# Two-layer graph network on one core: lags and order of the stages in the node loop of layer 0

### What does this kernel compute?

```python
h = jnp.maximum(_layernorm(x, axis=-1), 0.0)
bases = jnp.einsum('nc,bcd->nbd', h, bases_W).reshape(n, BASES * HEAD_D)
w = h @ comb_W + comb_b
w = jax.nn.softmax(w.reshape(n, HEADS, BASES * N_AGG), axis=-1)
# a node's own share (symadd over its loop), with the mixing weights w:
z = jnp.einsum('nhba,nbad->nhd', w, aggs).reshape(n, OUT_C)
x = x + z + bias
```

### Which lines change?

Only the order and the lags of the stages change, and `statistics` is cut in two halves of 4 tiles each. Softmax (`highest`, `shift`, `exponent`) goes from lag 1 to 2, products, lone, sums and weigh from 2 to 3, `scale_sources` from 1 to 2, `normalise` from lag 0 at the end of ScalarE's list to lag 1 at its head, and the stores of sources and weights follow one round later. VectorE's list now begins with the products; TensorE's sums stand between turns and project.

```diff
-            skewed(sp, GM, (load, 0), (store_sources, 2), (store_weights, 3), (store_x1, 4), peel=2, width=4)
+            skewed(sp, GM, (load, 0), (store_sources, 3), (store_weights, 4), (store_x1, 4), peel=2, width=4)
...
-            skewed(pool, GM, (pick, 2), (scales, 0), (add_lone, 2), (weigh, 2), (scale_sources, 1), width=4)
+            skewed(pool, GM, (add_lone, 3), (weigh, 3), (scale_sources, 2), (pick, 2), (scales, 0), width=4)
...
-            skewed(act, GM, (columns, 1), (copy_sums, 3), (copy_bases, 1), (put_x1, 3), (exponent, 1), (normalise, 0), width=4)
+            skewed(act, GM, (normalise, 1), (columns, 1), (copy_sums, 3), (exponent, 2), (copy_bases, 1), (put_x1, 3), width=4)
...
-            def statistics(g, slot, turn):
+            def first_statistics(g, slot, turn):
                 v.wait_ge(s_rows[slot], 32 * (turn + 1))
                 if after(g, 1):
                     v.wait_ge(s_spread, g)
-                for j in range(T2):
+                for j in range(TILES):
+                    v.bn_stats(stats[:, j, :], rows[:, slot, j, :])
+
+            def last_statistics(g, slot, turn):
+                for j in range(TILES, T2):
                     last = v.bn_stats(stats[:, j, :], rows[:, slot, j, :])
                 last.then_inc(s_moment, 1)
...
-            skewed(v, GM, (statistics, 0), (weight_sums, 2), (sums, 0), (highest_first, 1), (means, 0), (shift_first, 1), (variances, 0),
-                   (highest_second, 1), (shift_second, 1), (products, 2), width=4)
+            skewed(v, GM, (products, 3), (highest_first, 2), (highest_second, 2), (shift_first, 2), (shift_second, 2), (first_statistics, 0),
+                   (weight_sums, 2), (last_statistics, 0), (sums, 0), (means, 0), (variances, 0), width=4)
...
-            skewed(pe, GM, (turns, 1), (project, 1), (back, 3), (add_first, 2), (add_second, 2), width=4)
+            skewed(pe, GM, (turns, 1), (add_first, 3), (add_second, 3), (project, 1), (back, 3), width=4)
```

### Where does the old version spend its time?

The page is one execution under the profiler, slowest core; times in us unless marked ns, Lnnn a source line. Parts: engine busy times, 40 slices in busy tenths (PEclk is TensorE's granted clock), DMA queues, the critical chain, the costliest instruction groups (busy, mean ns, idle before and its releaser), DMA issues. The chain is left out here.

```text
span 7280.9 us, 132657 instructions
## 1 busy us (share of the span) xinstructions
PE 5933.1 (81%) x34252; PEld 4382.3 (60%) x34252; DVE 6175.9 (85%) x19145; ACT 3266.3 (45%) x7159; POOL 4955.6 (68%) x5304
## 2 busy tenths in 40 slices
PE   7688888887888888876777777776799999999999
PEld 3477777776777777763444444443566666666666
DVE  8788888887888787867888888876999999999998
ACT  0255555553222222223444344443466666666665
POOL 0266666667777777766777777775666666666665
PEclk9799999998888888885666666666899999999999
DMA  0155555554333433321112222221222222222221
GB/s 4 54 187 187 187 187 184 187 184 160 113 119 117 122 119 123 121 82 49 51 53 54 55 56 56 56 56 46 63 73 73 73 70 73 73 71 72 73 73 58
DMA packets 564823, 694.73 MB, mean 95 GB/s; under 512 B 124095, under 2 KB 328038, under 8 KB 564714
## 3 DMA queue, kind: packets, MB, share of 16 engines
q1 hardware_dynamic: 483178, 529.13, 22.6%
q0 software_dynamic: 81536, 164.42, 7.9%
HBM read 348.94 MB, written 359.88 MB: 97 GB/s over the span
## 5 line engine op out<-in xcount | busy, mean ns | idle before, releaser
L938 DVE TENSOR_TENSOR e_prod<-e_target,e_ps_aggs 128x2048 f32<-128x2048 f32 x392 | 870.1, 2281 | 286.2 <-PE e_ps_sum L1008 286.2
L1121 POOL DMA_INDIRECT e_rows<-x,index x784 | 780.9, 996 | 240.2 <-issue 239.6
L1008 PE MATMUL e_ps_sum<-ident,e_prod 128*128 128x128 f32 x6272 | 873.7, 303 | 0.0
L1748 PEld LDWEIGHTS n_ps_y<-n_w,n_hidden 128*128 128x128 f32 x6272 | 776.6, 191 | 140.9 <-issue 95.6
L1748 PE MATMUL n_ps_y<-n_w,n_hidden 128*128 128x128 f32 x6272 | 846.2, 281 | 0.0
L1008 PEld LDWEIGHTS e_ps_sum<-ident,e_prod 128*128 128x128 f32 x6272 | 842.6, 161 | 0.0
L1743 PE MATMUL n_ps_hid<-n_x3T,n_w 128*128 128x512 f32 x1568 | 791.0, 607 | 0.4 <-ACT n_x3T L1531 0.4
L1477 POOL TENSOR_TENSOR n_scales<-n_spreads,n_half 128x8 f32<-128x8 f32 x196 | 320.6, 1636 | 663.4 <-DVE n_spreads L1645 663.4
L1549 ACT ACTIVATE n_normed<-n_rectified,n_shift,n_scales 128x128 f32<-128x128 f32 x784 | 323.0, 482 | 503.8 <-POOL n_shift L1479 503.8
L1537 ACT ACTIVATE n_hidden<-n_ps_hid,n_b 128x512 f32<-128x512 f32 x784 | 511.6, 676 | 56.4 <-PE n_ps_hid L1743 56.4
L873 POOL DMA_INDIRECT x<-e_outrow,index x392 | 446.1, 1138 | 127.0 <-issue 118.2
(11 more groups left out here) (271 smaller groups left out, 16259.2 us busy)
## 6 DMA issues: line engine op xcount, KB each, us to landing
sources<-tb_source SPq DMA_DIRECT2D x196, 256.0 KB, 2.2
targets<-tb_weight SPq DMA_DIRECT2D x196, 256.0 KB, 2.8
targets<-tb_x SPq DMA_DIRECT2D x196, 256.0 KB, 3.1
x<-tb_x SPq DMA_DIRECT2D x196, 256.0 KB, 3.3
e_same<-same SPq DMA_DIRECT2D x196, 256.0 KB, 3.2
attended<-e_zeros SPq DMA_DIRECT2D x98, 512.0 KB
n_rows<-x SPq DMA_DIRECT2D x196, 256.0 KB, 2.6
n_attended<-attended SPq DMA_DIRECT2D x196, 256.0 KB, 2.8
```

Source lines behind the costliest of these rows:

```text
L938: v.tensor_tensor(prod[:, j, :, :].rearrange("p k (h d) -> p k h d", h=HEADS0), target[:, slot, j, 0:C].rearrange("p (h k o) -> p k h o", ...
L1008: last = pe.matmul(into, prod[:, j, k, :], ident[:, :], start=False, stop=(k == MIX - 1), is_transpose=True)
L1121: pool.indirect_dma_start(rows[:, slot, k, :], None, dram["x1"], bass.IndirectOffsetOnAxis(ap=column_of(keep, GE, k // TILES, g, k % TILES ...
L1748: last = pe.matmul(p_y[slot % 2][:, j, :], hidden[:, k, j * P:(j + 1) * P], w2[:, k, :], start=False, stop=(k == CH - 1 and j == TILES - 1))
```

### How fast was the old version?

| | |
|---|---|
| median of 3 runs | 7278.66 us (7277.0 to 7280.6) |
| profiled execution, its time | 7282.18 us |
| its span | 7280.9 us |
| TensorE matmuls busy | 5933.1 us, 81% |
| VectorE busy | 6175.9 us, 85% |
| ScalarE busy | 3266.3 us, 45% |
| GpSimd busy | 4955.6 us, 68% |

### Faster or slower?

Slower: a run takes 6.1% more time than it did.

The changed kernel takes 7722.65 us (median of 4 runs, 7709.95 to 7727.97) against 7279.23 us: ratio 1.0607, 95% interval 1.0589 to 1.0625, or 443 us slower. The forecast said slower, but 7495 us with at most 7555: the way was right, the size was half.

A forecast was written before the change was run, and what follows sets the result against it. The prediction took a node-stage round of 13.85 us, with TensorE working almost throughout, as the bound; 2.37 + 0.78 - 0.95 = +2.20 us, 98 times, is +216 us: 7495 us, range 7440 to 7555.

The forecast's parts named there:

- the chain through x1 and normalise: TensorE after the second back: waits for second x1 (0.63), first half of normalise (1.59), handoff (0.15), 2.37 us a round.
- the forecast's whole sum: Node stage, per round: 2.37 pause + 0.78 longer second-turn wait - 0.95 wait for base removed = +2.20 us.
- where the change put normalise: ScalarE: normalise, 3.18 us running under the sums before, claimed to be newly behind put_x1, with TensorE's turns needing it.
- The second circle: Exponent behind copy_sums delays scales through weight sums, picked and selfs; a loop of nearly equal length, adding some tenths us.
- matmuls at their old durations: TensorE's second turn: wait 1.56 us instead of 0.78, reckoned with the first turn still at 0.63.
- The other side: Engines run far enough apart that normalise is ready before back ends; only 0.95 goes: 7186 us; chance of faster 0.09.

### Why the forecast had the way right and the size wrong

**The main cause.** The new orders close two circles through ScalarE, and VectorE, which was to profit, ends up waiting. (A circle is a loop of waits through several engines that each round must run once.) In the first, TensorE runs the turns directly behind back, which turns the sums back, while ScalarE must copy the second result of back (x1) and do half of normalise in between. In the second, ScalarE does the exponent of the softmax only behind the copies of the sums; VectorE's weight sums and statistics and GpSimd's selfs and scales follow it, and the next round's normalise, turns and sums need them. The pause of 3.07 us that they leave TensorE in each round lowers its clock as well, to 0.50 of full speed behind it. After the change the two are nearly equally long, and the second ends last by 0.74 us: that long normalise waits for its shift after x1 is done. The proof is the kernel with the same deeper lags of softmax and products and the same list of VectorE in which both circles are open (back and x1 one round later, exponent and normalise earlier on ScalarE): 7157 us, 0.982 of the time before, against 7723 for the change. With exponent alone moved from there behind x1 and the copies of the sums, it took 8060 us.

**Right: the chain through x1 and normalise.** The prediction said that TensorE would stand still after back for x1 and the first half of normalise, 2.37 us, where normalise used to run under the sums. With the exponent ahead of the sums' copies, which takes the other circle out, this wait measured 2.24 us, and the kernel still took 7586 us. With 14 transposes of no use in the pause besides, the rounds that ran at a granted clock of 1.00 took 15.79 us, 1.94 more than the 13.85 before; the forecast's whole sum was 2.20.

**Slightly wrong: where the change put normalise.** I wrote that the change puts normalise behind x1 on ScalarE. Lag 0 at the end of a list and lag 1 at its head are the same place, so normalise stood behind x1 before, too. New was that TensorE's sums no longer stand between back and the turns. The same holds for the exponent, which the prediction saw newly behind the copies of the sums: it stood behind them before, too. But then TensorE formed the sums one step ahead of their copies (lags 2 and 3), and they lay ready, as the trace of the kernel before shows (the last group of sums, then the copies, without a wait):

```profile
1505.71 0.60 PE L763 MATMUL tb_ps_sum<-ident,tb_prod 128*128 128x128 f32 x4
1508.68 1.26 ACT L599 ACTIVATE tb_sumT<-tb_ps_sum,tb_b_out 128x512 f32<-128x512 f32 x2
```

Now both have lag 3, the second copy waits 1.73 us for its sums, and exponent behind it. Exponent itself lost its step ahead of the weight sums in the same way (lags 1 and 2, now both 2): they waited 6.65 us for it.

**Too small: the second circle.** The prediction gave it "some tenths". It is 0.74 us of wait in the round as traced, but it was worth more: with the exponent moved ahead the kernel gained 136 us, 1.4 us a round; the granted clock rose with it, from 0.82 to 0.86. And it isn't only a top-up: with the sums put ahead of the turns, so that they could fill the pause, the kernel still took 7691 us, because base, which the sums need, comes from GpSimd behind the same scales and arrived 3.70 us late.

**The step that failed: matmuls at their old durations.** The sum has no term for the clock: it left turns (0.63 us each) and sums as they were in a round in which TensorE hardly paused, and its granted clock was 1.00. After the change it idles 3.07 us in each round, the granted clock falls to 0.50, which is 1.2 GHz instead of 2.4, and the turns take 1.1 us and the sums 5.72 us. With 18 useless transposes in the pause the sums took 4.46 us, and the kernel 7567 us: the clock's price is at least 155 us, for that run was granted 0.96 and not 1.00. The Trainium skill says the same in "TensorE: Matmul & The Clock Gate", Part 1: the idle state is the slow one, and activity releases it. The trace agrees: 0.50 behind the pause, 0.97 behind the turns and the first sums.

**The sum mended.** I forecast 2.20 us a round, and 4.49 were measured as the mean of all rounds. Rounds at the full clock give the parts: 13.85 us before; 15.79 with the chain alone; 16.57 with the shift's wait as well (the changed kernel with 18 transposes in the pause). So the chain costs 1.94, the second circle 0.78, and the clock the rest: the mean round after the change is 18.64, 2.07 longer than 16.57, while the mean before, 14.15, had lost 0.30 that way already (one of its rounds in seven or eight took 15.6 us at a granted clock of 0.89), which leaves 1.77. Together that is 4.49. By this reckoning the step that the sum left out, the clock, is nearly as large as the chain. In the round shown, one of the shorter, it appears as sums of 5.72 us instead of 4.46 and 0.88 instead of 0.46 from the second turn to the sums.

**The other side.** The forecast's way to a faster kernel, engines far enough apart that normalise is ready before back ends, at 7186 us, didn't happen in the change: normalise stands behind the second x1 in ScalarE's list, and even with its shift ready 4.9 us early it started only after x1. In the kernel with open circles normalise is done in time, at 7157 us.

**Left open.** Back's later round and normalise's earlier place were tried only together. Which share each has, and whether VectorE's order would have gained without either, wasn't tried.

### What carries over to other kernels?

When stages of a software pipeline change places, follow each circle through the lists of all engines to its start, not only the wait that is to go, and count for each handover by how many steps the maker runs ahead of the taker: a deeper lag on the maker alone takes that lead away. A stage that takes part in no data dependency (here the copies of the sums ahead of the exponent) closes a circle by standing ahead in a queue. Where a change makes TensorE pause in every round, don't keep the durations from a round without pauses; look for rows at the lower clock, and price the work behind the pause by them.

### What did the runs show of the hardware beyond that?

In the new order of VectorE two small instructions are slower for the same work. The statistics' sum over 8 columns takes 645 ns instead of 333 and lessmean 564 ns instead of 161 (views by line, VectorE, 700 to 1400 us, after and before):

```profile
L704 DVE SCALAR_TENSOR_TENSOR tb_tmp<-tb_stats 128x8 f32<-128x8 f32 x37 | 23.9, 645 | 0.0
L712 DVE TENSOR_SCALAR tb_lessmean<-tb_tmp 128x8 f32<-128x8 f32 x37 | 20.9, 564 | 2.2
```

```profile
L700 DVE SCALAR_TENSOR_TENSOR tb_tmp<-tb_stats 128x8 f32<-128x8 f32 x50 | 16.7, 333 | 0.0
L708 DVE TENSOR_SCALAR tb_lessmean<-tb_tmp 128x8 f32<-128x8 f32 x50 | 8.0, 161 | 0.0
```

In the round shown they now run (1505.01 to 1506.27 us) while GpSimd works on selfs (1504.93 to 1506.24); before, lessmean ran with GpSimd idle. The Trainium skill's "GPSIMD Engine Reference", section 1, Specifications, says that GpSimd shares its SBUF interfaces with VectorE, with contention where VectorE's instruction has two SBUF inputs or runs in a two-port mode. The sum has two such inputs, lessmean one, and no run shows its mode. The trace of the changed kernel fits sharing: lessmean took 492 to 593 ns in the 95 rounds in which it overlapped selfs, and 170 or 171 in the 3 in which it didn't, the last of them here behind the round shown:

```profile
1504.93 1.31 POOL L557 TENSOR_TENSOR tb_selfs<-tb_mix,tb_picked 128x256 f32<-128x256 f32 x2
1505.69 0.58 DVE L712 TENSOR_SCALAR tb_lessmean<-tb_tmp 128x8 f32<-128x8 f32 x1
...
2086.05 1.30 POOL L557 TENSOR_TENSOR tb_selfs<-tb_mix,tb_picked 128x256 f32<-128x256 f32 x2
2087.41 0.17 DVE L712 TENSOR_SCALAR tb_lessmean<-tb_tmp 128x8 f32<-128x8 f32 x1
```

No run moves one of the two alone, so the cause isn't proven. Of the 0.7 us at most 0.46 lie on the softmax circle of the round shown: that long GpSimd's scale waited for VectorE, having been busy with selfs until then.
